# Second attention of a small language-model tower: score products over 128 rows, with zeroed keys in a second tile, and one context buffer

## What was changed

The tile of stacked keys gets a second copy, one for each head of a pair. A head's keys are loaded into its own rows of its own copy, and the other rows of that copy are zero, put there once by GpSimd before the first load. The queries of both heads stay in one tile, whose unused rows are zeroed once too. A score product then uses all 128 rows of both tiles; the other head's queries meet zeros. The buffer for the contexts, which held two batches in turn, holds one.

```diff
-        q_st, k_st = sb("q_st", [P, 2, T], F32R), sb("k_st", [P, 2, T], F32R)
+        q_st, k_st = sb("q_st", [P, 2, T], F32R), sb("k_st", [P, 2, 2, T], F32R)
...
-        ctx_all = sb("ctx_all", [P, 2 * ROW])
+        ctx_all = sb("ctx_all", [P, ROW])
...
-        passed, vones = sem("passed"), sem("vones")
+        passed, vones, st_blank = sem("passed"), sem("vones"), sem("st_blank")
...
-                    for st, qk, parts in ((q_st, 0, ((0, 2, 0), (2, 1, 0))), (k_st, 1, ((0, 1, 0), (1, 2, 0)))):
+                    for st, qk, parts in ((q_st, 0, ((0, 2, 0), (2, 1, 0))), (k_st[:, s, :, :], 1, ((0, 1, 0), (1, 2, 0)))):
...
             store(0, 0)
+            sp.wait_ge(st_blank, 2)
             loads(0, True)
...
             norm.pool_rstd(pool, S.minus_half, 0)
+            pool.memset(q_st[:, :, :].bitcast(F32), 0.0).then_inc(st_blank, 1)
+            pool.memset(k_st[:, :, :, :].bitcast(F32), 0.0).then_inc(st_blank, 1)
...
-                dve.tensor_copy(ctx_now[:, :, :].rearrange("p t c -> p (t c)"), ctx_all[:, ds((b & 1) * ROW, ROW)]).then_inc(ctx_copied, 1)
+                dve.tensor_copy(ctx_now[:, :, :].rearrange("p t c -> p (t c)"), ctx_all[:, :]).then_inc(ctx_copied, 1)
...
-                flat = ctx_all[:, ds((b & 1) * ROW + head * HD + 2 * half * D, D + QUAD * HD)]
+                flat = ctx_all[:, head * HD + 2 * half * D:head * HD + 2 * half * D + D + QUAD * HD]
...
-                        pe.matmul(scores[t], q_st[64 * s:64 * s + 3 * HD, parity, t * P:(t + 1) * P],
-                                  k_st[64 * s:64 * s + 3 * HD, parity, 0:n], start=True, stop=True).then_inc(s_done, 1)
+                        pe.matmul(scores[t], q_st[:, parity, t * P:(t + 1) * P], k_st[:, s, parity, 0:n], start=True, stop=True).then_inc(s_done, 1)
```

## The program it belongs to

```python
b, n, _ = x.shape                      # 8, 512
h, hd = 16, 16                         # heads, features of a head
q, k, val = proj(Wq), proj(Wk), proj(Wv)          # (b, h, n, hd)
R = jnp.abs(pos[:, None] - pos[None, :])
R_hat = (1.0 + jnp.exp(vv)) / (1.0 + jnp.exp(vv - wv * R))
scores = jax.nn.relu(jnp.einsum('bhqd,bhkd->bhqk', q, k)) * R_hat[None]
scores = jnp.where(causal[None, None], -jnp.inf, scores)
attn = jax.nn.softmax(scores / np.sqrt(hd), axis=-1)
ctx = jnp.einsum('bhqk,bhkd->bhqd', attn, val)
return ctx.transpose(0, 2, 1, 3).reshape(b, n, h * hd) @ Wo + bo
```

## Where the time went without the edit

| | |
|---|---|
| time, median of 3 runs | 2568.11 us (2562.83 to 2569.23) |
| the profiled execution | 2563.9 us, span 2562.1 us |
| granted TensorE clock, mean over the span | 0.917 |
| TensorE busy | 2165.1 us (85%) |
| VectorE busy | 1613.2 us (63%) |
| ScalarE busy | 1337.6 us (52%) |
| GpSimd busy | 727.4 us (28%) |
| first and last score product start (line 2249) | 1640.4 and 2224.3 us |

### Its profile

The page is one execution under the profiler, slowest core; times in us unless marked ns, Lnnn a source line. Parts: engine busy times, 40 slices in busy tenths (PEclk is TensorE's granted clock), DMA queues, the critical chain, the costliest instruction groups (busy, mean ns, idle before and its releaser), DMA issues. The chain is left out here.

```text
span 2562.1 us, 43979 instructions
## 1 busy us (share of the span) xinstructions
PE 2165.1 (85%) x13087; PEld 1681.3 (66%) x13087; DVE 1613.2 (63%) x4682; ACT 1337.6 (52%) x2662; POOL 727.4 (28%) x837
## 2 busy tenths in 40 slices
PE   3899999999999999959885486389888889879892
PEld 2788888887888888846564365256555556555682
DVE  4555565556555655546774575687777778866335
ACT  3344454445444544435554565388777778811330
POOL 5111111111111111123354565022222222246452
PEclk8899999999999999979997698699889899989896
DMA  5720010001000000022222332522212222142556
GB/s 111 172 34 0 9 36 1 0 9 37 1 0 9 3 1 1 1 79 51 36 58 58 108 109 87 195 77 77 70 53 61 77 76 77 37 137 91 168 169 238
DMA packets 212265, 167.48 MB, mean 65 GB/s; under 512 B 109184, under 2 KB 170160, under 8 KB 212080
## 3 DMA queue, kind: packets, MB, share of 16 engines
q1 hardware_dynamic: 192608, 121.80, 18.0%
q0 software_dynamic: 14240, 38.35, 4.8%
q10 hardware_dynamic: 5232, 5.14, 0.6%
HBM read 91.07 MB, written 74.14 MB: 64 GB/s over the span
## 5 line engine op out<-in xcount | busy, mean ns | idle before, releaser
L633 PE MATMUL psum_o<-w_s,hid_s 128*128 128x256 f32 x3072 | 384.0, 284 | 19.0 <-ACT hid L437 19.0
L619 PE MATMUL psum_h<-xn2T_s,w_s 128*128 128x512 f32 x1536 | 389.1, 403 | 9.2 <-issue 4.6
L633 PEld LDWEIGHTS psum_o<-w_s,hid_s 128*128 128x128 f32 x3072 | 371.8, 188 | 26.9 <-issue 19.0
L436 ACT ACTIVATE hid_s<-psum_h,b 128x512 fp32r<-128x512 f32 x256 | 176.2, 688 | 391.3 <-PE psum_h L619 375.6
L619 PEld LDWEIGHTS psum_h<-xn2T_s,w_s 128*128 128x128 f32 x1536 | 282.6, 190 | 90.8 <-ACT hid L437 22.4
L2134 DVE CUSTOM_DVE_ANT_0 ra_z<-ra_psum_s,rhat 128x128 f32<-128x128 f32 (+3 forms) x512 | 228.6, 483 | 91.0 <-PE ra_psum_s L2249 76.7
L2084 ACT ACTIVATE ra_z<-ra_z,ra_nm 128x128 f32<-128x128 f32 (+3 forms) x512 | 244.7, 555 | 0.0
L2013 POOL TENSOR_SCALAR_AFFINE_SELECT ra_z<-ra_z 128x512 f32<-128x512 f32 x128 | 81.2, 635 | 453.6 <-DVE ra_z L2171 453.6
L2261 PE MATMUL ra_psum_p<-ident,ra_z 128*128 128x128 f32 x1280 | 185.0, 296 | 1.0 <-ACT turned L2076 1.0
L2249 PE MATMUL ra_psum_s<-ra_k_st,ra_q_st 48*128 48x128 f32 (+3 forms) x512 | 129.1, 371 | 64.3 <-DVE ra_mx L2134 48.0
L520 DVE TENSOR_TENSOR hid_s<-hid,hid_s 128x1024 fp32r<-128x1024 f32 x128 | 156.1, 1223 | 41.4 <-ACT hid L437 40.3
(11 more groups left out here) (394 smaller groups left out, 4280.1 us busy)
## 6 DMA issues: line engine op xcount, KB each, us to landing
ex_slots<-blank SPq DMA_DIRECT2D x1, 10296.0 KB, 33.7
ex_zT<-ex_slots SPq DMA_DIRECT2D x78, 132.0 KB
ex_rows<-ex_slots SPq DMA_DIRECT2D x8, 1056.0 KB, 9.6
w<-in_L_tok_w SPq DMA_DIRECT2D x8, 1024.0 KB
ra_scratch<-ra_hi SPq DMA_DIRECT2D x32, 256.0 KB
ra_scratch<-ra_lo SPq DMA_DIRECT2D x32, 256.0 KB
ra_q_st<-ra_scratch SPq DMA_DIRECT2D x128, 64.0 KB, 1.8
ra_k_st<-ra_scratch SPq DMA_DIRECT2D x128, 64.0 KB, 1.8
```

The lines of the kernel that those rows point to most:

```text
L436: act.activation(hid_s[:, 0, m, :], psum_h[:, m % 2, :], ACT.Gelu, bias=b1[:, m:m + 1])
L619: mm = pe.matmul(psum_h[:, m % 2, :], w1_s[:, w_part, k, m * P:(m + 1) * P], xn2T_s[:, x_part, k, :], start=(n == 0 and k == 0), stop=(n = ...
L633: mm = pe.matmul(psum_o[:, t // 2, (t % 2) * D:(t % 2 + 1) * D], hid_s[:, h_part, m, t * P:(t + 1) * P], w2_s[:, w_part, m, :], start=(n = ...
```

## On the chip

Change in run time: -0.59%.

| | before | after |
|---|---|---|
| time, median | 2565.69 us (8 runs, 2562.83 to 2569.23) | 2550.98 us (8 runs, 2547.12 to 2561.53) |
| ratio after / before | | 0.9941, 95% interval 0.9925 to 0.9957 |
| profiled execution, span | 2562.1 us | 2549.2 us |
| granted TensorE clock, mean | 0.917 | 0.915 |
| TensorE busy | 2165.1 us | 2132.2 us |

The kernel became 14.7 us faster. In the two profiles the second attention is 22 us shorter and starts 8 us later. That start also differs between profiles of kernels whose score products are alike, so part of the 22 us is scatter of one execution: four profiles with 48-row score products have 577 to 584 us from the first to the last score product, two of the changed kernel have 562.0 and 562.5.

A forecast was written before the change was run, and what follows sets the result against it. TensorE was taken as busy for most of the second attention; removed work and additions counted 0, and a possible 10 to 20 us from a sooner full clock led from 2568.11 to 2559 us, range 2537 to 2573.

The forecast's parts named there:

- Nothing that shows as time is removed: Second attention: a matmul streams the same columns with 48 or 128 rows, so the 512 products cost what they cost now.
- The clock brings the gain: TensorE after batch starts: fuller rows may bring full clock back sooner, worth 10 to 20 us; faster by over 0.3%: 0.47.
- 15 products fewer: Batch start: 18 score products start in 30 us, against 11 per 10 us at full clock; loses about 15 us.
- the 30 us that it hung on a slow return: Six batch boundaries: of up to 90 us lost, perhaps a third, 30 us, hangs on the clock's slow return.
- The way to the other side: Score products: more rows stop weight loads running beside the product before; 20 ns on each of 512, 10 us, so 2578.
- Memsets and context place cost nothing: Two GpSimd memsets, 1.8 and 0.9 us, end off the path before first scores; one context place adds no wait: 0.

## Review

### Why the kernel became faster, and where the prediction was right and wrong

**The main cause.** TensorE waits where a product that uses 48 rows of its array meets one that uses 128, and the change took these meetings away. Each head has four score products between transposes, or projection products, that use 128 rows. With 48 rows in the score products it is 1036 ns from the last transpose ahead of them to the first of the ten transposes behind them, with 128 rows 754 ns; behind eight projection products 1143 and 849 ns, behind four 1352 and 1064 ns. That is 282, 294 and 288 ns for 59, 28 and 18 heads: 16.6 + 8.2 + 5.2 = 30 us; the ten transposes themselves, 57 ns shorter for each of 128 heads, add 7 us. About 37 us of TensorE time came free. With the changed kernel's tiles but 48-row score products the kernel took 0.9997 of the time before (0.9980 to 1.0014), so nothing else of the change counts. And when each head of the changed kernel got one extra product of zeros, it cost 14.5 us more with 48 rows (2576.62 us) than with 128 (2562.08 us, same chip), the whole gain, though all score products kept their 128 rows. The runs show when TensorE waits, not what it does in that time.

**"Nothing that shows as time is removed": wrong, and this is the step that failed.** The prediction compared mean lengths of single products, 436 ns with 48 rows and 403 ns with 128 (the tower's), and put what the fuller rows take away at 0. The lengths are indeed alike, 436 ns before and 438 after. But in a row of products the weights of the next one go in while the last one runs (ten transposes of 296 ns each stood in 1.31 us), and the length of one product doesn't show whether they could. The trace before did: the load for the ten transposes started with its product, not ahead of it, after 0.25 us in which the load side stood idle. Over the stage this idle, put down to "issue", came to 31.9 us for the transposes; after the change it is 5.1 us. The Trainium skill, page "TensorE: Matmul & The Clock Gate", section "Step-by-step: what each phase is for", says that a weight load is pulled ahead of running products when the row groups don't conflict or when it goes to the background buffer, and that the time of a load goes by its columns, not by its rows. The trace agrees on the single load (199 ns with 48 rows, 205 ns with 128) but the stream was not indifferent to the rows: 48 of them cost 282 ns a head. The same page, section "The mechanism", says that a load overlaps a running product only when the row groups differ. Here, with 128 rows on both sides, the load for the transposes started at 2185.26 us, while the last score product is listed until 2185.54. With 96 rows beside 128 the kernel kept the gain (0.9932), and with 64 beside 128 it did not (0.9992). So the measurements decide against that as a rule for this case.

**"The clock brings the gain": not needed, so the number came near by luck.** The prediction said that fuller rows might bring the full clock back sooner after each batch's start, worth 10 to 20 us. The busy times of TensorE, its weight loads, VectorE, ScalarE and GpSimd from 1700 to 2150 us and then the granted clock, before:

```profile
1700.00:2150.00 450.00, 405.99 (x2558) 265.07 (x2558) 350.63 (x1455) 348.13 (x753) 101.69 (x222) 0.92 0.24 70
```

After:

```profile
1700.00:2150.00 450.00, 387.94 (x2693) 280.01 (x2692) 365.02 (x1521) 363.45 (x788) 105.70 (x232) 0.94 0.26 76
```

0.92 and 0.94 are about 72 and 54 us at the low level of 1.2 GHz (the missing share times two times 450 us), so there was less low clock in this stretch. As work at the low level takes at most twice as long, 18 us less of it are worth at most 9 us, by this estimate. But the gain doesn't need it. The two kernels with an extra product in each head, over 48 rows and over 128, differ by 14.5 us, and their granted clock was the same over all runs, 0.9173 and 0.9171. And the gain stands where the clock never fell. Sixty us of the last batch before, at full clock:

```profile
2160.00:2220.00 60.00, 55.77 (x429) 37.98 (x429) 55.54 (x241) 56.15 (x126) 16.25 (x38) 1.00 0.20 54
```

And after:

```profile
2150.00:2210.00 60.00, 52.83 (x436) 39.15 (x433) 56.69 (x247) 57.48 (x127) 16.81 (x38) 1.00 0.21 54
```

In both the clock is 1.00. The last batch took 52.0 us from its first head to its last before and 50.5 after, and the shortest interval from head to head in it went from 2.85 to 2.68 us. Whether the fewer us at 1.2 GHz add a little of their own in the change itself, or only follow from the shorter stage, stays open.

The working was rough besides: 15 products fewer at 11 in 10 us are 13.6 us, not 15, so six batch starts make 82 us, not 90. The batch start that it read had 17 us at the low level, where the 72 us over the six make 12 each. All 72 us could cost 36 us at most, so the 30 us that it hung on a slow return were close to everything there was to win.

**The way to the other side, that full rows keep a load from running beside the product before: the reverse of what was measured.** It was priced at 20 ns for each of 512 products, 10 us slower. The gap ahead of the first score product fell, from 203 to 28 ns, and it was the 48-row products that cost 282 ns or more for each head beside full ones.

**Memsets and context place cost nothing: right.** The memsets took 0.9 and 1.8 us and ended at 1623 us, 25 us ahead of the first scores; the kernel before with only its context buffer cut to one place took 1.0001 of the time before.

**The size.** 2559 us was forecast from 2568, 9 us less; 2550.98 from 2565.69 was measured, 14.7 us less, inside the range of 2537 to 2573. The term that would have given it was put at 0, and another, which isn't needed, stood in its place.

**Why 37 us of TensorE gave 15.** In most heads the interval from one to the next fell, as it should where TensorE sets the pace: heads 4 to 5 of a looped batch from 4.77 to 4.11 us, 5 to 6 from 4.77 to 4.43, 8 to 9 from 4.78 to 4.34. In others time was given back. In all, the intervals that fell sum to about 4 us a looped batch and those that grew to about 2. Head 11 to 12 grew from 3.88 to between 4.81 and 5.11 us, since the keys of head 12 were loaded behind eight stores of the next batch in one queue; with four of the stores issued earlier it fell to 3.80 us, and the batches in the loop went from 73.1 to 72.3 us. In the kernel before, the same move of the stores gave 0.9991 and left the interval at 3.88 us: that queue became a limit only when TensorE got quicker. Head 6 to 7 grew from 4.46 to 5.2 or 5.4 us; there, as the timeline of one batch has it, the next projection waits for VectorE's subtraction of the part before it out of the one PSUM bank that both use (waits for `ra_lo` on the load side, 9.3 us before, 15.3 after); no run took that wait away. And the first two intervals of a batch, 14.3 us with the loop's turn in them, didn't move. Whether VectorE limits any of the rest is not settled. With its 480 ns floor operation moved to GpSimd the changed kernel took 0.9949 of the time before, no better than the change alone (0.9941); but the operation takes 1590 ns on GpSimd, so the move may have cost what it saved.

### What to carry to other kernels

In a stream of full-height products and transposes, look at the start of the first weight load ahead of and behind each product of 48 or 64 rows. If it starts together with its own product, and the load side shows a short idle put down to "issue" each time, try zero rows that bring the product to 96 or 128 rows. Here they took the wait away and left the product's own length as it was (436 and 438 ns). Judge such a change by the starts from group to group and not by the mean length of one instruction. And when an engine gets quicker, look at the in-order queue that feeds it: what stood there in time before can be late now.

### What the runs showed of the hardware that was not expected

- Products of 48 rows among products of 128 rows cost 175 to 200 ns on one side and about 90 ns on the other, in medians over the stage, and products of 64 rows have the same gaps (202 and 324 ns). With 96 rows nothing shows (28 and 236 ns; ratio 0.9932 against 0.9941 with 128).
- One product of 48 rows is enough for both sides: an extra product of 128 columns in each head started 326 ns behind the last score product and 256 ns ahead of the next transpose with 48 rows, 235 and 60 ns with 128.
- From the last transpose of a head to the first output product, which uses 32 columns of the array, it is 203 ns before and after alike, and that load too starts together with its product. No run here changed the width, so whether width costs what height does was not tried.
